# A macaron block (FFN, FFT convolution, FFN): input cast ahead into a bf16 copy, activation loads on another queue, and a separate output buffer in the convolution

**Trace summary.** One profiled execution on the slowest core, in us unless ns is written; L12 is line 12 of the kernel. 1 busy time (PEld: TensorE's weight loads), 2 busy tenths in 40 slices (PEclk: granted clock), 3 DMA queues, 4 the chain that ended last, 5 costly groups with the idle time before them and its releaser, 6 DMA issues.

```text
span 8323.0 us, 128607 instructions; the slowest of 8 cores (8174.7 to 8323.0 us)
## 1 busy us (share of the span) xinstructions
PE 6852.3 (82%) x40728; PEld 3722.9 (45%) x40728; DVE 2300.0 (28%) x3924; ACT 1687.4 (20%) x2768; POOL 298.7 (4%) x293
## 2 busy tenths in 40 slices
PE   0799719999998988975788787887698998989899
PEld 0466403333343433333666566665543443434343
DVE  0222102222222222213344444444322222222222
ACT  0122101111122122212223222222111111111111
POOL 0000000000000000001011100111000000000000
PEclk9877757778999999996577666766699999999999
DMA  9422374433544535433010100001244535445453
GB/s 117 77 60 55 87 193 94 93 83 82 112 96 97 114 83 109 102 77 74 27 42 17 42 34 34 30 29 42 83 113 104 122 88 126 103 112 119 99 121 89
DMA packets 1811142, 703.14 MB, mean 84 GB/s; under 512 B 1712288, under 2 KB 1745312, under 8 KB 1806880
## 3 DMA queue, kind: packets, MB, share of 16 engines
q1 hardware_dynamic: 947024, 402.86, 18.6%
q10 hardware_dynamic: 798720, 201.38, 10.8%
q0 software_dynamic: 64784, 90.68, 7.3%
HBM read 621.61 MB, written 138.54 MB: 91 GB/s over the span
## 4 chain that ended last, share of the span: by engine, by line
PE 73%; DMA 8%; DVE 5%; ACT 4%; issue 3%; another core or an unknown queue 3%; SPq 1%; POOL 1%; DVEq 0%; ACTq 0%; POOLq 0%
PE pb L872 16%; PE pb L882 15%; PE pb L490 9%; PE pb L923 8%; PE pbf L923 8%; PE pb L399 4%; DMA f3wgT<-s_wgT 3%; PE pb L613 3%; PE pb L618 3%; PE pb L581 2%; DVE p2win L82 2%; PE pb L587 1%; ACT f1lnsl L82 1%; PE pb L364 1%
## 5 line engine op out<-in xcount | busy, mean ns | idle before, releaser
L872 PE MATMUL pb<-f3lnsl,f3wgT 128*128 128x512 bf16 x3072 | 751.8, 389 | 171.6 <-DMA f3wgT<-s_wgT 148.9
L872 PE MATMUL pb<-f1lnsl,f1wgT 128*128 128x512 bf16 x3072 | 793.6, 405 | 114.0 <-DMA f1wgT<-s_wgT 88.9
L882 PE MATMUL pb<-f1lnsl,f1wuT 128*128 128x512 bf16 x3072 | 777.6, 399 | 0.7 <-DMA f1wuT<-s_wuT 0.7
L882 PE MATMUL pb<-f3lnsl,f3wuT 128*128 128x512 bf16 x3072 | 732.3, 381 | 0.5 <-DMA f3wuT<-s_wuT 0.2
L82 DVE TENSOR_TENSOR f3hid<-f3silu,pb 128x512 bf16<-128x512 bf16 x384 | 264.0, 688 | 1262.1 <-ACT f3silu L82 1258.1
L82 DVE TENSOR_TENSOR f1hid<-f1silu,pb 128x512 bf16<-128x512 bf16 x384 | 264.0, 688 | 1200.2 <-ACT f1silu L82 1194.5
L872 PEld LDWEIGHTS pb<-f3lnsl,f3wgT 128*128 128x128 bf16 x3072 | 303.6, 99 | 556.0 <-issue 213.1
L872 PEld LDWEIGHTS pb<-f1lnsl,f1wgT 128*128 128x128 bf16 x3072 | 311.8, 103 | 532.7 <-issue 294.3
L882 PEld LDWEIGHTS pb<-f1lnsl,f1wuT 128*128 128x128 bf16 x3072 | 313.0, 102 | 407.2 <-issue 159.8
L82 ACT ACTIVATE f1silu<-pb 128x512 bf16<-128x512 f32 x384 | 229.5, 598 | 1234.2 <-PE pb L882 1167.5
L490 PE MATMUL pb<-t_B,gsb 128*64 128x128 bf16 x4096 | 475.0, 409 | 1.6 <-issue 1.6
(11 more groups left out here) (120 smaller groups left out, 7287.2 us busy)
## 6 DMA issues: line engine op xcount, KB each, us to landing
f1wuT<-s_wuT ACTq DMA_DIRECT2D x384, 256.0 KB, 3.6
f1wgT<-s_wgT SPq DMA_DIRECT2D x384, 256.0 KB, 3.6
f3wuT<-s_wuT ACTq DMA_DIRECT2D x384, 256.0 KB, 3.6
f3wgT<-s_wgT SPq DMA_DIRECT2D x384, 256.0 KB, 3.6
out<-f3res SPq DMA_DIRECT2D x16, 2048.0 KB, 10.9
s_that<-t_thre SPq DMA_DIRECT2D x64, 256.0 KB, 2.8
s_that<-t_thim SPq DMA_DIRECT2D x64, 256.0 KB, 3.3
f1xsl<-xT POOLq DMA_DIRECT2D x16, 1024.0 KB, 14.7
```

The lines of the kernel that those rows point to most:

```text
L872: rec.add("tensor", lambda t, c=c, sl=sl, q=q: t.matmul(pg[q][:, 0:SB], wgT[:, sl * NCH * P + c * P:sl * NCH * P + (c + 1) * P], lnsl[i % ...
L882: rec.add("tensor", lambda t, c=c, sl=sl, q=q: t.matmul(pu[q][:, 0:SB], wuT[:, sl * NCH * P + c * P:sl * NCH * P + (c + 1) * P], lnsl[i % ...
```

**Starting point.**

- time, median of 2 runs: 8403.73 us (8386.76 to 8420.71)
- profiled execution: 8324.58 us, span 8323.0 us
- PE busy: 6852.3 us (82%)
- DVE, ACT busy: 2300.0 us (28%), 1687.4 us (20%)
- DMA share of slices 1 and 2 of 40 (0 to 416 us): full, then 0.4
- `x1sl` load, 2048 KB, issue to landing: 9.1 us, 8 times
- TensorE waits for `x1sl` in all: 232.2 us, 8 times, longest 100.4 us
- `f1xsl` and `f3xsl` loads, 1024 KB, issue to landing: 14.7 us and 12.0 us (median of 16 each)
- TensorE waits for `f1wgT`: 88.9 us, 20 times
- TensorE waits for the Square of x (`f1lnsl`, `f3lnsl`): 50.6 and 51.8 us, 15 times each

**Reference program.**

```python
def ffn(x, w_gate, w_up, w_down):
    h = silu(x @ wg.T) * (x @ wu.T)
    return h @ wd.T
def attn(x, t):                       # causal long convolution along the sequence
    xf = rfft(x, n=L, axis=1); tf = rfft(t, n=L, axis=0)
    return irfft(xf * tf[None], n=L, axis=1)[:, :n, :]

x = x + 0.5 * ffn(layernorm(x))
x = x + attn(layernorm(x), t)
x = x + 0.5 * ffn(layernorm(x))
```

**Patch.** There are three parts. (1) A DMA on GpSimd's queue, put down third of all instructions, casts all of xT (32 MB f32) into the internal bf16 tensor `s_xbf` (16 MB); the first FFN loads its blocks from there. (2) The block loads of both FFNs are issued by SyncE instead of GpSimd, at the same place of the program; the wait for the store of the block before moves from the down product to the ScalarE copy behind it. (3) In the convolution, the output slab gets a buffer of its own, `xre` and `xim` move into `p2win`, and the load of `x1sl` no longer waits for the store of the output slab.

```diff
+        self.s_xbf = d("s_xbf", [DIM, SEQ], BF16, kind="Internal").ap()
...
         rec.add("gpsimd", lambda g: g.dma_start(out=self.ident[:, :], in_=self.c_in["c_id"][:, :]),
                 incs=[("cst", 16)])
+        rec.add("gpsimd", lambda g: g.dma_start(out=self.s_xbf[:, :], in_=self.xT[:, :]),
+                incs=[("xbf", 16)])
...
+                if jj == 0 and rec.n("xev" + sfx) > 0:
+                    tw.append(("xev" + sfx, rec.n("xev" + sfx)))
+                    tw.append(("x2e" + sfx, rec.n("x2e" + sfx)))
+                    tw.append(("nyev" + sfx, rec.n("nyev" + sfx)))
...
+                        if mode == "x" and ch2 == 0 and rec.n("xev" + sfx) > 0:
+                            w.append(("xev" + sfx, rec.n("xev" + sfx)))
+                            w.append(("i1e" + sfx, rec.n("i1e" + sfx)))
+                            w.append(("x2e" + sfx, rec.n("x2e" + sfx)))
...
+                if nb == 0 and hh == 0:
+                    x2w.append(("x2out", rec.n("x2out")))
...
-            "xre": self.alloc("xre", [P, 1024], BF16),
-            "xim": self.alloc("xim", [P, 1024], BF16),
         }
+        bufs["xre"] = bufs["win"][:, 5120:6144]
+        bufs["xim"] = bufs["win"][:, 6144:7168]
+        bufs["x2sl"] = self.alloc("x2sl", [P, SEQ], BF16)
...
-        bufs["x2sl"] = bufs["win"][:, 0:SEQ]
...
                 out=bufs["x1sl"][:, :], in_=self.s_x1[g * P:(g + 1) * P, :]),
                 waits=[("x1out", rec.n("x1out")), ("r2ld", rec.n("r2ld")),
-                       ("x2ex", rec.n("x2ex")), ("x2out", rec.n("x2out")),
-                       ("thout", rec.n("thout")), ("dbgout", rec.n("dbgout"))]
+                       ("x2ex", rec.n("x2ex")), ("dbgout", rec.n("dbgout"))]
...
-        xin = (self.xT if f1 else self.s_x2).rearrange("(c p) s -> p c s", p=P)
+        xin = (self.s_xbf if f1 else self.s_x2).rearrange("(c p) s -> p c s", p=P)
...
-            lw = []
+            lw = [("xbf", 16)] if f1 else []
...
-            rec.add("gpsimd", lambda gg, i=i, xs=xs: gg.dma_start(
+            rec.add("sync", lambda sy, i=i, xs=xs: sy.dma_start(
                 out=xsl[xs].rearrange("p (c s) -> p c s", c=NCH),
                 in_=xin[:, :, i * SB:(i + 1) * SB]),
                 waits=[w for w in lw if w[1] > 0], incs=[(T("xld%d" % xs), 16)])
...
-                    if i > 0:
-                        dw.append((("x1out" if f1 else "o_out"), 16 * i))
...
+                sev = [(T("dmm"), rec.n(T("dmm")))]
+                if dt == 0 and i > 0:
+                    sev.append((("x1out" if f1 else "o_out"), 16 * i))
...
-                    waits=[(T("dmm"), rec.n(T("dmm")))],
+                    waits=sev,
```

More of the change, by code:

```diff
@@ L633, in x2ev @@
                     return v.engine_nop()
-                rec.add("vector", x2ev,
-                        waits=[("i2" + sfx, rec.n("i2" + sfx)),
-                               ("nyev" + sfx, rec.n("nyev" + sfx))],
+                x2w = [("i2" + sfx, rec.n("i2" + sfx)),
+                       ("nyev" + sfx, rec.n("nyev" + sfx))]
+                if nb == 0 and hh == 0:
+                    x2w.append(("x2out", rec.n("x2out")))
+                rec.add("vector", x2ev, waits=x2w,
                         incs=[("x2e" + sfx, 1)])
@@ L792, in prologue @@
                 waits=[w for w in lw if w[1] > 0], incs=[(T("xld%d" % xs), 16)])
-            sqw = [(T("xld%d" % xs), 16 * (i // nxs + 1)), (T("std"), rec.n(T("std")))]
+            xrdy = (T("xld%d" % xs), 16 * (i // nxs + 1))
+            sqw = [xrdy, (T("std"), rec.n(T("std")))]
             if i >= 2:
@@ L800, in prologue @@
                 waits=sqw, incs=[(T("sqd"), 1)])
-            stw = [(T("xld%d" % xs), 16 * (i // nxs + 1)), (T("row"), rec.n(T("row"))),
+            stw = [xrdy, (T("row"), rec.n(T("row"))),
                    ("cst", 32), (T("l2row"), rec.n(T("l2row")))]
```

**Forecast.** TensorE was taken to bound nearly all of the kernel, idle for DMAs where the change acts. 150 - 35 + 35 = +150 us on 8404 gives 8554; the forecast was 8545 us, range 8450 to 8640 us.

**After the run.** Slower: a run takes 2.2% more time than it did.

The changed kernel takes 8505.45 us (median of 13 runs, 8396.53 to 8747.53) against 8403.73 us (median of 10 runs, 8229.42 to 8635.38). In some executions of either kernel the cores of one die run at a lower granted clock and end later, and the comparison leaves those out: by it the changed kernel takes 1.0215 times as long, 95% interval 1.0161 to 1.0268. It is slower; whether by more or by less than 2% is not settled. The time lies inside the range that was forecast, on the side that was forecast.

What follows compares the result with a forecast made beforehand.

Steps and rivals of the forecast that it cites:

- the largest term: Start of the kernel: the new 16384 KB cast goes ahead of the weight casts and adds 150 us.
- The start: TensorE's wait for the first window of t, behind the weight casts on GpSimd's queue: the new cast adds 150 us.
- Nothing hides the cast: At the start, no other work covers the 150 us that the new cast adds on GpSimd's queue.
- The convolution: Seven input slab loads no longer wait for the output slab's store; sharing DMA engines, 5 us each, 35 us back.
- The FFNs: Block loads on SyncE's queue: 110 us lost at 30 borders, 75 us saved from contention, net 35 us slower.
- Both halves: In the FFNs: 110 us lost by later block loads at 30 borders, and 75 us saved by less contention.
- The return: FFN borders, block load no longer beside store and weight load: about 4 us per f3, 1 us per f1, 75 us.
- The start of the Square: At FFN borders, Square waits for the later block load: 3.7 us later at 30 borders, 110 us.
- the 6.2 us of the forecast: FFN block load on SyncE's queue: a load of this size takes about 6.2 us, so Square begins near 7109.7.
- The sum: Whole kernel: start 150, convolution 35 back, FFNs net 35, together +150 us on 8404 us, giving 8554 us.
- The way to a faster kernel that was named: Whole kernel: cast adds 50 us, block loads land in time, contention goes: -120 us, 8285 us; faster by over 2%: 0.04.

**Why the prediction was right.**

The time, 8505.45 us, lies inside 8450 to 8640 us, 40 us under the 8545 us forecast, and slower came out as forecast. That the number came so close is partly luck: the medians of the two kernels lie only 101.7 us apart, while the ratio of 1.0215 means 177 us and core 4 of the two traces 222 us, and three terms of the forecast were mis-sized. What was right is the largest term and its mechanism. **The main cause of the longer time is the cast of the whole input, put in one piece ahead of the weight casts: TensorE's first matmul waits 413.7 instead of 256.0 us.** Added alone to the kernel before, the cast made this wait 411.9 us and the core's span 160 us longer, and left the other stages within 7 us. Cut into 64 pieces that ran beside the spectrum work, it took the wait back to 254.9 us with the spectrum stage at 742.2 us.

Point by point, on core 4 of the traces (f1 and f3 are the first and the second FFN):

- *The start: the cast adds 150 us at the rate of the weight casts behind it (56.3 us for 6144 KB).* Right. The cast landed in 154.2 us, and the start grew by 157.7 us. The rate of a neighbour of the same kind on the same queue was a good price, although the cast's rows are longer.
- *Nothing hides the cast.* Right for the place where it was put. It isn't true of the work as such: the spectrum stage leaves DMA share 0.19 to 0.28 in use, and the cast fits there in pieces. In one piece it doesn't: moved behind the last window load of t, it stretched the spectrum stage from 740 to 891.2 us, since a 256 KB store took up to 109.6 us to land beside it.
- *The convolution: 35 us back, 5 us at each of 7 group borders, since the slab load no longer waits for the store.* The mechanism was right, the size was not: the stage became 12.7 us shorter (12.7 to 17.5 us over cores 4 to 7), and the waits for the slab 21.6 us less (228.5 to 206.9 us), 20.0 us of it at the 7 borders. The slab load used to follow the landed store, 7.4 + 8.5 = 15.9 us at one border; now it is issued 0.5 us behind it and takes 11.7 us. That is about 3.7 us at a border by the DMAs, and 2.9 us by TensorE's waits (20.0 / 7). With the load issued ahead of the store, the load took 9.5 us and the convolution another 22.6 us less (11 to 28 us over the four cores). Why the stage gained 9 us less than its waits isn't settled.
- *The FFNs: 110 us for the block load that is issued later on SyncE's queue, less 75 us for less contention, net 35 us.* The sign was right, and the net was too small: +55.1 us in f1 and +24.6 us in f3, 80 us in all. With the block loads issued by GpSimd again, f1 took 2495.8 us and f3 2342.4 us, so the move costs 68 + 19 = 87 us on this core; the 68 us stand on its neighbours too (53 to 68 us), the 19 us not (18 us on core 5, and 9 to 10 us the other way on cores 6 and 7). The bf16 source and the moved wait for the store together give back about 13 us in f1. Both halves were mis-sized. The return was taken too high: the wait for gate weights fell by 40.6 us in f3 (140.6 to 100.0) and 10.8 us in f1 (92.0 to 81.2), 51 us and not 75. The start of the Square was priced well for f3 (3.9 us later at one border, 3.7 us forecast; the load took 6.5 us). But the 6.2 us of the forecast were those of a store of the same size, and in f1 the load landed in 8.0 us. TensorE's waits at the 30 borders grew from 103.9 us (for the Square) to 199.7 us (for the load), 95.8 us. And a clock effect was left out: behind the new wait the sums of x run at a granted clock of 0.50 instead of 1.00, 623 against 394 ns each (394 ns again in f3 with the loads back on GpSimd's queue), and the sums of the squares win back only a part (in f3 468 against 572 ns). By TensorE's busy time the sums of x took 49.7 us more and those of the squares 25.5 us less in both FFNs, so this half comes to 120 us and not 110. Of the 80 us, these terms (120 - 51) give 69; the rest isn't settled.
- *The sum: 150 - 35 + 35 = +150 us on 8404 us.* That makes 8554 us; the forecast says 8545 us and gives no reason for the 9 us. The comparison of whole kernels gives 0.0215 x 8229.42 = 177 us on the fastest execution before; core 4 of the two traces gives 222 us. Either way it is more than forecast: on core 4 the FFNs cost 45 us more, the convolution gave back 22 us less and the start cost 8 us more, and all three add to the time.
- *The way to a faster kernel that was named (the cast at several times the rate, the block loads landing in time, all contention gone).* None of its conditions held: 154.2 us for the cast, TensorE waiting at all 30 borders, and 181.2 us of waits for gate weights left.

**What to carry to other kernels.**

Before a big copy is put ahead of the first compute, look at what stands behind it on its queue, and price it at the rate of its neighbours there: here 16 MB of output meant 158 us more of idle TensorE. Moving it later was not enough here, since the one large DMA held up the small stores of another queue; in 64 pieces, paced by the work of a stage whose DMA share was 0.19 to 0.28, it cost 2 us there. A prefetch that moves to another queue is only as early as the instruction ahead of it there: the last block load of the second FFN was issued 93 us before its use in the kernel before and 7 us before it after. That cost 68 us in the first FFN, and 19 us in the second on the core that was read (there the cores disagree).

**What was not expected.**

- A 256 KB store took 109.6 us to land beside a 16 MB cast that another engine had issued, against 2.6 us in the kernel before. In a stretch of 40 us the cast's queue had 138 packets of about 31 KB and the store's queue 123 of about 1.9 KB; over 105 us the store's queue had 1.5% of the DMA engines' time.
- Of two transfers of 2048 KB issued together on one queue, the first landed in 7.3 us (the store) or 9.5 us (the load), and the second in 11.7 us (the load) or 14.1 us (the store). With the one that the compute waits for issued first, the convolution took 22.6 us less on core 4 (11 to 28 us over cores 4 to 7).
